# Three key buffers, 20 up pieces moved behind the keys, homes of their own for the query pieces

**Profiler page.** The page is one execution under the profiler, slowest core; times in us unless marked ns, Lnnn a source line. Parts: engine busy times, 40 slices in busy tenths (PEclk is TensorE's granted clock), DMA queues, the critical chain, the costliest instruction groups (busy, mean ns, idle before and its releaser), DMA issues.

```text
span 1802.2 us, 25921 instructions; the slowest of 8 cores (1791.5 to 1802.2 us)
## 1 busy us (share of the span) xinstructions
PE 1685.3 (94%) x7878; PEld 762.3 (42%) x7878; DVE 1145.0 (64%) x1743; ACT 839.3 (47%) x1230; POOL 107.8 (6%) x85
## 2 busy tenths in 40 slices
PE   4988878789899999999999999995999999999999
PEld 2444323344344444444444444442444444444444
DVE  6998667868767777777777767653435343443443
ACT  3878767757556666666656666651010100000000
POOL 0031030000001111110100000000000000000000
PEclk9999999899999999999999999997999999999999
DMA  9999898767724444444323333349396864667671
GB/s 290 305 288 292 223 307 255 217 189 213 211 76 127 126 132 138 128 138 114 103 93 112 113 116 94 94 114 284 101 223 179 192 158 117 152 155 161 134 176 53
DMA packets 305529, 301.60 MB, mean 167 GB/s; under 512 B 208240, under 2 KB 255344, under 8 KB 304496
## 3 DMA queue, kind: packets, MB, share of 16 engines
q1 hardware_dynamic: 292720, 253.80, 52.1%
q10 hardware_dynamic: 12672, 46.14, 7.7%
HBM read 191.89 MB, written 57.67 MB: 138 GB/s over the span
## 4 chain that ended last, share of the span: by engine, by line
PE 77%; DVE 9%; DMA 5%; issue 5%; SPq 2%; ACT 2%; DVEq 0%; ACTq 0%
PE P L1366 21%; PE P L1408 21%; PE P L1348 19%; PE P L1447 6%; PE P L1331 3%; PE P L1334 3%; PE P L1427 2%; DMA wring<-wgT 2%; DVE qneg L565 2%; SPq L410 2%; DVE bnst L547 1%; DVE xn L555 1%; DVE pneg L579 1%; DMA wring<-wq 1%; PE P L1248 1%
## 5 line engine op out<-in xcount | busy, mean ns | idle before, releaser
L1143 ACT COPY P<-P 128x512 f32<-128x512 f32 x216 | 123.5, 572 | 652.1 <-PE P L1408 492.3
L1366 PE MATMUL P<-wu,xset 128*128 128x512 fp8e4 x1792 | 424.0, 380 | 0.0
L746 DVE SCALAR_TENSOR_TENSOR h_sb<-P,cgu,g_sb 128x512 f32<-128x512 f32 x256 | 186.8, 748 | 176.3 <-ACT g_sb L1070 150.2
L1408 PE MATMUL P<-wdb,h 128*128 128x512 fp8e4 x1280 | 286.7, 379 | 0.0
L1366 PEld LDWEIGHTS P<-wu,xset 128*128 128x128 f16 x1792 | 175.4, 98 | 212.4 <-issue 1.4
L1348 PE MATMUL P<-gT,xset 128*128 128x512 fp8e4 x896 | 221.7, 380 | 0.0
L1408 PEld LDWEIGHTS P<-wdb,h 128*128 128x128 f16 x1280 | 125.2, 98 | 151.1
L1348 PE MATMUL P<-wg,xset 128*128 128x512 fp8e4 x672 | 173.3, 381 | 0.0
L1084 ACT ACTIVATE hq<-h_sb,hsc 128x1024 int16<-128x1024 f32 x128 | 146.1, 1146 | 33.2 <-DMA hq_s<-hq 27.6
L753 DVE TENSOR_REDUCE hm<-h_sb 128x1 f32<-128x1024 f32 x128 | 150.8, 1214 | 6.3
L892 DVE SCALAR_TENSOR_TENSOR xres<-P,cdv,xres 128x512 f32<-128x512 f32 x96 | 70.3, 747 | 105.5 <-PE P L1408 83.8
(11 more groups left out here) (96 smaller groups left out, 1770.1 us busy)
## 6 DMA issues: line engine op xcount, KB each, us to landing
wring<-wgT SPq DMA_DIRECT2D x64, 512.0 KB, 15.2
wring<-wuT SPq DMA_DIRECT2D x64, 512.0 KB, 7.6
dring<-wdT SPq DMA_DIRECT2D x64, 512.0 KB, 4.1
hq_s<-hq SPq DMA_DIRECT2D x128, 256.0 KB, 2.5
xring<-x ACTq DMA_DIRECT2D x32, 512.0 KB, 9.8
xring<-x SPq DMA_DIRECT2D x32, 512.0 KB, 6.3
xres<-x SPq DMA_DIRECT2D x32, 512.0 KB, 4.5
y<-xres ACTq DMA_DIRECT2D x32, 512.0 KB, 5.9
```

What stands on the lines that cost most here:

```text
L746: e.scalar_tensor_tensor(h_sb[t % 2][:, jj * 512:(jj + 1) * 512], bank, col(cgu, 2 * t + 1), g, ALU.mult, ALU.mult).then_inc(M["h"], 1)
L1143: e.copy(out, bank).then_inc(M[event], 1)
L1366: inst = e.matmul(side[n % 3], blk(rows_of, k), wu8[:, k * I + jj * 512:k * I + (jj + 1) * 512], start=(k == 0), stop=(k == 7))
L1408: inst = e.matmul(bank, blk(hpart(p, part), k), half(wdb[b], k), start=(k == 0 and not seeded), stop=(k == 15), skip_group_check=True)
```

**Timings so far.**

| | before |
|---|---|
| time, median of 3 runs | 1806.49 us (1801.28 to 2079.07) |
| the profiled execution's time | 1804.13 us |
| its slowest core's span | 1802.2 us |
| TensorE busy | 1685.3 us (94%) |
| VectorE busy | 1145.0 us (64%) |
| ScalarE busy | 839.3 us (47%) |
| GpSimd busy | 107.8 us (6%) |
| DMA moved | 301.60 MB, mean 167 GB/s |

**Task.**

```python
xn = layernorm(x)                                 # x: 16 x 2048 x 1024
query, key, value = xn @ Wq, xn @ Wk, xn @ Wv
gq = sum_s(query * softmax(query * SCALE))        # one row for each sequence
p = gq * key
gk = sum_s(p * softmax(p * SCALE))
attn = query + (gk * value) @ Wr
q8 = lambda a: clip(round(a * 127 / max|a|), -128, 127) * max|a| / 127   # by rows
q3 = lambda w: clip(round(w / mean|w|), -1, 1) * mean|w|                 # whole matrix
g, u = q8(xn) @ q3(w_gate).T, q8(xn) @ q3(w_up).T           # 1024 -> 4096
y = x + attn + q8(silu(g) * u) @ q3(w_down).T               # 4096 -> 1024
```

**Change tried.**

- Keys: the third PSUM buffer `P67` joins `P01` and `P23`; `key(t)` waits for the weighting of tile t-3, no longer t-2, and `key_sum` follows two tiles behind, no longer one.
- Of the 64 weight pieces 44 (`KR`) are rounded beside the keys; the other 20, all of w_up, get a ring of 8 buffers of their own and are rounded beside the gate products of tiles 0 and 1. Those two tiles now run 16 gate products first and then 16 up products (`alone`); silu writes into h_sb.
- The block sums T1, T2 and N4 stay on VectorE, cut into pieces of 1024 columns; T3 goes to GpSimd. The 32 absolute sums of w_down move to the up products (8) and to tiles 2 and 3 (12 each).
- Query pieces 0 to 7 of the joint matrix get a home each, and SyncE loads them, ahead of the down weights; ScalarE loaded them through four buffers, in turns with `hidden_up`. `hidden_load(3)` moves behind the last stores of hidden rows and the first two turned tiles.

```diff
+KR = 44
+    uring = cut(sb("uring", [128, 4 * D], F32, 88.25), 4, D)
+    uring += cut(sb("uring2", [128, 4 * D], F32, 120.25), 4, D)
-    jring0 = jring[0:2] + xres[2:4]
+    jfirst = jring[0:2] + xres + [hrow[1][1][:, i * 2048:(i + 1) * 2048].bitcast(F32)
+                                  for i in range(2)]
+    three = [P01, P23, P67]
...
         if t < 9:
             return t - 1
-        if t < 15:
-            return 7 + ((t - 8) * 10) // 6
-        return 17 + ((t - 14) * 47 + 16) // 17
+        return 7 + ((t - 8) * (KR - 7) + 22) // 23
...
+    def down_sums(t, jj):
+        return 8 + 12 * (t - 2) + (3 * jj + 1) // 2
...
             def key(t):
-                e.wait_ge(M["p_w2"] if t >= 2 else M["q_w2"], t - 1 if t >= 2 else NT - 1 + t)
+                if t >= 3:
+                    e.wait_ge(M["p_w2"], t - 2)
...
-                project(t, wk_sb[t // NTB], "k")
+                project(t, wk_sb[t // NTB], "k", three[t % 3])
...
                 key(t)
                 if t == 0:
                     query_sum(NT - 1)
-                else:
-                    key_sum(t - 1)
...
+                if t >= 2:
+                    key_sum(t - 2)
+            key_sum(NT - 2)
             key_sum(NT - 1)
+            key_column(0)
...
+            def up_piece(i):
+                if i >= 8:
+                    e.wait_ge(M["tern"], KR + i - 7)
+                elif i in (0, 4):
+                    e.wait_ge(M["k"], (NTB, NT)[i // 4])
+                e.dma_start(out=uring[i % 8], in_=piece_src(("rndu", KR - 32 + i))).then_inc(
+                    M["u_ld%d" % (i % 8)], 16)
...
+            def alone(a, gate):
+                jj, t = divmod(a, 2)
...
+                if t == 0 and jj % 2 == 0:
+                    e.wait_ge(M["tern"], 4 * jj + (8 if gate else 40))
+                if a >= 2:
+                    e.wait_ge(M["g" if gate else "h"], a - 1)
...
+                    inst = e.matmul(half(P01 if gate else P23, t), blk(xset[0], 8 * t + k),
+                                    w[:, c:c + 512], start=(k == 0), stop=(k == 7))
+                inst.then_inc(M["ga" if gate else "gu"], 1)
-            for t in range(ND):
+            for a in range(16):
+                alone(a, True)
+                if a == 1:
+                    key_column(1)
+            for a in range(16):
+                alone(a, False)
+            for t in range(2, ND):
                 for jj in range(8):
                     gate_up(t, jj)
...
+            for a in range(16):
+                jj, t = divmod(a, 2)
+                e.wait_ge(M["ga"], a + 1)
+                silu(t, jj, half(P01, t), h_sb[t][:, jj * 512:(jj + 1) * 512], col(cgu, 2 * t))
+                if a < 64 - KR:
+                    round_piece(KR + a)
+                if a in (4, 10):
+                    rows_up(2 + a // 10)
+            for a in range(16):
+                if a + 16 < 64 - KR:
+                    round_piece(KR + a + 16)
+                if a >= 8:
+                    sum_abs(2, a - 8)
...
+            for a in range(16):
+                if a < 64 - KR:
+                    ternary(KR + a)
+                if a == 0:
+                    e.wait_ge(M["k_sum"], NT)
+                if a % 2 == 0:
+                    gate_block(a // 2, gT1, gB12, gB11)
+                if a == 1:
+                    key_total(1)
...
+            for a in range(16):
+                jj, t = divmod(a, 2)
+                if a + 16 < 64 - KR:
+                    ternary(KR + a + 16)
+                hidden(t, jj, half(P23, t), h_sb[t][:, jj * 512:(jj + 1) * 512])
+                if jj >= 4:
+                    hidden_max(t, jj - 4)
...
             e.wait_ge(M["up"], NUP)
-            for b in range(4):
+            for m in range(2, 8):
+                query_load(m)
+            for b in range(6):
                 wd_load(b)
             x_rest(0)
             x_rest(1)
-            wd_load(4)
-            wd_load(5)
-            hidden_load(3)
             for c in range(4):
                 for t, cc in quantised_beside(NP, c):
                     hq_store(t, cc)
             wd_load(6)
             turn_xn(0)
             turn_xn(1)
+            hidden_load(3)
...
-            joint_load(2)
-            joint_load(3)
             whole = [key for c in range(4) for key in quantised_beside(NP, c)]
-            for key in whole[0:4]:
+            for key in whole:
                 hidden_up(*key)
-            for i in range(4):
-                joint_load(4 + i)
-                hidden_up(*whole[4 + i])
```

More of the change, by code:

```diff
@@ L242, in piece_at @@
     def piece_at(p):
+        if p not in POS:
+            i = p[1] + 32 - KR
+            return uring[i % 8], "u_ld%d" % (i % 8), 16 * (i // 8 + 1)
         i = POS[p]
@@ L256, in build_nc @@
     VALUE = [("wv", k) for k in range(8)] + [("wr", k) for k in range(8)]
-    JOINT = [("wq", k) for k in range(8)] + [("wr", 8 + k) for k in range(8)]
-    JOINT += [("wq", 8 + k) for k in range(8)]
+    JOINT = [("wr", 8 + k) for k in range(8)] + [("wq", 8 + k) for k in range(8)]
     VFIRST = 36
@@ L275, in joint_at @@
             return vring[i % 2], "v_ld%d" % (i % 2), 16 * (i // 2 + 1)
+        if p not in JPOS:
+            return jfirst[p[1]], "q_ld%d" % p[1], 16
         i = JPOS[p]
-        return (jring0 if i < 8 else jring)[i % 4], "j_ld%d" % (i % 4), 16 * (i // 4 + 1)
+        return jring[i % 4], "j_ld%d" % (i % 4), 16 * (i // 4 + 1)
     def quad(p, c):
         return [(2 * p, c), (2 * p + 1, c + 4), (2 * p + 1, c), (2 * p, c + 4)]
-    chunks = [(t, jj) for t in range(ND) for jj in range(8)]
+    chunks = [(t, jj) for jj in range(8) for t in range(2)]
+    chunks += [(t, jj) for t in range(2, ND) for jj in range(8)]
     for p in range(FPAIR, NP):
@@ L294, in quantised_beside @@
         return [(t, c) for t in range(first, 2 * p)]
-    pieces = [(t - 1, c) for t in range(1, ND) for c in range(4)]
+    pieces = [(t, c) for t in range(ND - 1) for c in range(4)]
     for p in range(FPAIR, NP + 1):
@@ L406, in hidden_load @@
                 elif t == 3:
[L407 removed]
+                    e.wait_ge(M["wc0"], 16)
                 elif t >= 4:
@@ L415, in x_rest, with query_load @@
                     e.wait_ge(M["y_st%d" % (t % 4)], on_slot(4, t - 4))
[L416 to L419, removed]
+                else:
+                    e.wait_ge(M["wc0"], 2 * t + 6)
                 e.dma_start(out=xres[t % 4], in_=x_h[rows(t), :]).then_inc(
-                    M["xr_ld%d" % (t % 4)], 16)
+                    M["x_ld%d" % (t % 4)], 16)
+            def query_load(m):
+                e.dma_start(out=jfirst[m], in_=joint_src(("wq", m))).then_inc(
+                    M["q_ld%d" % m], 16)
             def value_load(i):
@@ L448, in sync_prog @@
             turn_xi(1)
-            pieces_through(rounded(63))
-            for j in range(4):
+            pieces_through(rounded(KR - 1))
+            for i in range(8):
+                up_piece(i)
+            x_again(4)
+            x_again(5)
+            for a in range(16):
+                if a + 8 < 64 - KR:
+                    up_piece(a + 8)
+                if a in (6, 12):
+                    turn_xi(2 + a // 12)
+            x_again(6)
+            x_again(7)
+            for i in range(16, 64 - KR - 8):
+                up_piece(i + 8)
+            for j in range(12):
                 down_piece(j)
-            for t in range(ND):
-                x_again(t + 4)
+            for t in (2, 3):
                 for jj in range(8):
-                    down_piece(8 * t + jj + 4)
-                    if t and 2 <= jj < 6:
-                        hq_store(t - 1, jj - 2)
+                    for j in range(down_sums(t, jj), down_sums(t, jj + 1)):
+                        if j + 4 < 36:
+                            down_piece(j + 4)
+                    if t == 2 and jj >= 2:
+                        hq_store(*pieces[jj - 2])
+                    if t == 3 and jj in (0, 1):
+                        hq_store(*pieces[6 + jj])
+                    if t == 3 and jj >= 2 and jj < 6:
+                        hq_store(*pieces[6 + jj])
                     if jj == 5:
@@ L478, in sync_prog @@
                         hidden_load(t)
+            e.wait_ge(M["up"], 16 * (NP - 1 - FPAIR))
+            for m in range(2):
+                query_load(m)
             e.wait_ge(M["up"], NUP)
-            for b in range(4):
+            for m in range(2, 8):
+                query_load(m)
+            for b in range(6):
                 wd_load(b)
@@ L518, in gpsimd_prog @@
                                 ALU.mult).then_inc(M["cv_wk"], 1)
+            e.wait_ge(M["k_sum"], NT)
+            e.wait_ge(M["tern"], 32)
+            e.wait_ge(M["ga"], 16)
+            for n in range(8):
+                c = slice(n * D, (n + 1) * D)
+                e.tensor_tensor(gT3[:, c], gB22[:, c], gB12[:, c], ALU.subtract,
+                                saturate=False).then_inc(M["gT3"], 1)
```

(137 more changed lines are left out.)

94 lines of the change are left out of this document (31 added, 63 removed).

**Forecast.** TensorE is busy for 94% of the span, so only its gaps can be won. From 1804 us, minus 19 (keys), plus 5 (roundings), plus 3 (down-weight sums), minus 4 (passage) gives 1789 us, range 1768 to 1808.

**After the run.** Change in run time: +0.41%.

| | before | after |
|---|---|---|
| median of 9 runs each | 1805.72 us | 1812.11 us |
| ratio, 95% interval | | 1.0041 (1.0033 to 1.005) |
| the profiled execution's time | 1804.13 us | 1815.47 us |
| its slowest core's span | 1802.2 us | 1813.9 us |
| TensorE busy | 1685.3 us | 1683.9 us |

The account below looks back on a forecast made before the run.

Parts of the forecast that it names:

- the keys: Key tiles, paced by a serial loop: fewer pieces bring late tiles from 5.7 to about 4.8 us, 19 us won.
- the passage: Passage to the down products: query pieces come in time, but hidden-row stores still queue behind loads; 4 us won.
- A third buffer lets TensorE run ahead, but does not shorten that loop: Keys: VectorE still takes one tile to its end before the next, so the third buffer leaves the loop's length.
- roundings beside the gate products: Tiles 0 and 1: 16 roundings and 16 silus on ScalarE, 29 us against 28 us of TensorE; 5 us lost.
- the sums of down weights: Absolute sums of the down weights, packed into two tiles: about 3 us lost.
- its strongest way to the other side: ScalarE's load beside first gate products and the longer load queue cost over 20 us, keys stay serial: 1812 us.

**Why the prediction was wrong.**

**The main cause: GpSimd's new work held up VectorE.** The step that failed is a term that the forecast put at nothing without a reason: the move of T3, one of the sums of weight blocks, from VectorE to GpSimd. In the kernel after, GpSimd's eight blocks of T3 ran for 19.43 us beside the last cappings of w_up pieces, in which VectorE limits rounded weights to -1 and 1. Cappings took 2.11 us instead of 0.69 us, a block sum 3.02 instead of 1.22 us, VectorE reached the hidden products late, TensorE waited 7.82 us for a PSUM half, and the 16 up products of tiles 0 and 1 took 38.7 us. With T3 left out they took 29.9 us: 8.8 us. With T3 put on VectorE beside tiles 2 and 3 they took 29.9 us as well, those tiles grew by only 0.5 us, and the kernel ran at 0.9992 (0.997 to 1.0014) of the time before, where the change as made ran at 1.0041 (1.0033 to 1.005). So without this one move no slowdown is left that the runs can tell from nothing. With no cappings beside it, the same GpSimd work left the up products at 28.6 us.

The Trainium skill ("SBUF — State Buffer", section "Who interferes with whom") says that VectorE and GpSimd share one pair of SBUF ports under an exclusive lock, that VectorE's casts and tensor-scalar operations in two-port modes and its operations with two SBUF inputs can contend for it, and that its reductions, and operations with at most one SBUF input outside those modes, do not. The rows agree on both sides, though none shows the lock itself: cappings, casts, row conversions and block sums grew; the hidden products (0.74 us) and the reductions (1.22 us) did not.

The collision decides that the kernel became slower, but it is a third of the miss. By the stages the forecast was 26.3 us too low: 9.7 us in the keys, 8.8 us by the collision, 6.8 us in the passage and 1.1 us before the block scheme.

**The keys: mechanism right, gain too large.** The forecast said that a serial loop of VectorE and ScalarE sets a key tile's pace, and that 20 fewer pieces would bring the late tiles from 5.7 to about 4.8 us: 0.9 us on 18 tiles, which is 16 us, and some 3 us on the early ones, 19 us in all. The late tiles went from 5.8 to 5.0 us, 14 us won, and the first 14 tiles won nothing: the keys went from 180.8 to 167.9 us. With all 64 pieces back they took 181.6 us, so the pieces were indeed the cause. Not seen was the handover: the column of the first sequence's global key, in the keys before, stands behind the last key sum now, because the third buffer lies on its bank. TensorE's first gate product comes 3.4 us after the last key sum instead of at once. The net gain is 9.3 us, half of the forecast.

**"A third buffer lets TensorE run ahead, but does not shorten that loop"** holds for the loop and misses one place. With 64 pieces the keys took 181.6 us, against 180.8 us with two buffers. With 44 pieces and two buffers they took 175.8 us, 7.9 us more than with three; 4.6 us of that is the one step in which the first sequence's sum is copied out (9.8 us with two buffers, 5.2 us with three). The other late steps took 80.1 and 79.1 us.

**Tiles 0 to 3: the sum right by luck, its parts wrong.** Forecast were 5 us for roundings beside the gate products and 3 us for the sums of down weights. Without the GpSimd collision (T3 on VectorE) tiles 0 to 3 took 122.6 us against 114.4 us before, 8.2 us more. But the roundings cost only 0.9 to 1.9 us of it in the gate products: 32.8 to 33.8 us, and 31.9 us with no piece to round. No run measures the sums of the down weights by themselves.

**The passage: what holds it up was right, the sign wrong.** The forecast saw that stores of hidden rows would still queue behind the loads and hold VectorE's joint sums, and counted 4 us won. It became 2.8 us longer (50.9 to 53.7 us): the transpose of 27.07 us left the queue, and the wait for the joint sums went from 18.6 to 21.1 us (medians of the cores). With the stores on a queue of their own the stage took 49.8 us, so their place in the queue is worth 3.9 us. Even then the wait was 12.6 us, while the 16 DMA engines were 99% busy with loads; whether the bytes themselves are the limit is not shown.

In sum, forecast -19 + 5 + 3 - 4 = -15 us. By the medians of the stages it was -12.9 + 3.6 for the keys, +7.9 and +8.8 in tiles 0 to 3 (without and by the collision), +1.1 before the block scheme and +2.8 in the passage: +11.3 us in the profiled executions, +6.4 us in the medians of the runs.

That 1812 us is also the time that the forecast gave for its strongest way to the other side is luck. That way took over 20 us from ScalarE's load beside the first gate products and from the longer load queue; measured were 0.9 to 1.9 us for the roundings and 2.8 us in the passage, and the collision was not in it.

**What to carry to other kernels.**

An engine that is idle is not free: before work goes to GpSimd, look at which VectorE operations will run beside it, and read their durations in a stretch where GpSimd is busy and in one where it isn't. Give it a stretch in which VectorE reads PSUM or reduces, or leave the work on VectorE where that has room: here T3 cost 0.5 us there. Taking one slow transfer out of a full queue wins nothing if the next ones fill the same time. A transfer that frees a buffer probably wants to stand ahead of bulk loads, not behind them; a queue of its own won 3.9 us here, a place ahead of the loads was not tried.

**What was not expected of the hardware.**

- Beside GpSimd's blocks (2.45 us, median) a VectorE capping takes 2.11 us instead of 0.69 us, and GpSimd is slowed as well: 19.43 us for the eight blocks beside cappings, 15.76 us without.
- A TensorE wait cost more than its length: after 7.82 us of idling, 24 matmuls took 7.01 us (5.4 us at the pace of the 88 that followed in 19.86 us). TensorE had stopped at 395.1 us; from 399.5 to 406.3 us its granted clock was 0.50, 1.2 GHz, and behind that 1.00, 2.4 GHz. Where the wait was absent the stage ran at 1.00.
- Stores of 256 KB that land in a median of 2.5 us over the kernel held the next rounding for 3 to 6 us each on a queue of their own, and the first for 14.68 us, while the DMA engines were 90 to 99% busy.
